# A list put ahead of the last own group, and work of rounds 3 to 5 moved, in a two-layer graph kernel on 8 cores

## The chip, the cores and the metric

The kernel runs on all 8 cores of one Trainium2 chip. The cores don't talk to each other; each reads its own copy of its inputs. The time is the device time of the slowest core in microseconds (us), less is better. Core 0 to 3 are one die, 4 to 7 the other.

## The reference

`x` is 4096 x 128, `adj` 4096 x 4096 with few ones (about 1 in 1000, symmetric, with a full diagonal).

```python
# layer 1: mean over the neighbours, a projection, a residual, a norm
a = (adj == 1).astype(x.dtype)
deg = jnp.sum(a, axis=1, keepdims=True)
x = layernorm(x + (a @ x / deg) @ W0.T + b0)
# layer 2: attention over the neighbours, a residual, a norm
Wh = x @ W1
f1, f2 = Wh @ a1, Wh @ a2
e = leaky_relu(f1[:, None] + f2[None, :], 0.2)
e = jnp.where(adj > 0, e, -9e15)
x = layernorm(x + elu(softmax(e, axis=1) @ Wh))
```

## The kernel before

Each core owns 512 nodes (4 own tiles of 128). Layer 2 needs layer 1's result for the own nodes and for all nodes that they reach. So the kernel has an own part and then rounds.

**The own part.** SyncE streams `x` transposed and then 8 own groups (columns of `adj` for the own nodes, 1 MB each) into 5 slots of `arena`. TensorE projects `x` (line 638) and sums each own group (line 652, 16 matmuls) from `own01`, an 8-bit copy that VectorE makes (line 895), for the last group ScalarE in two passes (lines 510 and 513). VectorE and ScalarE also find which other nodes are reached. `flag_nodes` marks them, `number_slots` on TensorE numbers them, `place_nodes` on VectorE lays out where each goes (lines 925 to 949, the last in four pieces), `list_nodes` on TensorE turns that into a list (line 671, 28 matmuls), and `index_nodes` writes `index` (lines 957 and 959). All this is done once early for the first two groups, and once in full. `mask` of the own tiles (line 982) is made from the last own group's data.

**Chunks.** A chunk is 128 reached nodes. `gather(k)` on GpSimd fetches their records by `index` with two indirect DMAs, `rec_first` (line 414) and `rec_rest` (line 416). There are 5 slots: 0 and 1 in `early_rec`, 2 to 4 in `arena`, where the own groups lay. Chunks 0 and 1 can be gathered from the early list; the branches of line 443 fetch those that were not. Chunk k + 5 is gathered in round k.

**Round r** works on chunk r. VectorE makes `a01` in two halves (lines 1027 and 1033; the second waits for `rec_rest`) and the chunk's mask. TensorE turns `a01` in two halves (`turn`, line 731), ScalarE copies each half to `a01t` (`front`, line 553), TensorE sums it (`aggregate`, line 745, 32 matmuls, by groups q = 0 to 7) and between the groups projects tiles of earlier rounds (`chain_turn` line 712 and `chain_project` line 718). VectorE sums up, GpSimd takes the root, ScalarE scales. From round 4 on there are scores: ScalarE makes `excess` (line 562), VectorE `masked` (line 1068), and TensorE attends the tile (`attend`, line 763). They need `e1_rows`, made once in round 3: VectorE scales `ident` by `f1` (line 1091), TensorE multiplies by ones (line 783), ScalarE takes the exponential (line 573). Each engine runs its own program in the order written; only semaphores tie them. 12 rounds run here, then the tail: the last tiles are attended in two pieces, and the output is normed and written.

Of the kernel before, what the change touches and what calls it, by code (L numbers as in the profile page):

```python
# [58 lines left out]
CHAIN_AT = ((1, 3), (5, 7))  # L59
EARLY = 2  # L60
# [25 lines left out]
OWN_FRONT = FIRST_SCORES + 2  # L86
# [8 lines left out]
def build(nc, xt, own_t, x_own, rec_first, rec_rest, w0t, b0, w1_all, out):  # L95
    ctx = ExitStack()
    with ctx:
# [3 lines left out]
        def sem(name):  # L101
            return ctx.enter_context(nc.semaphore(name))
# [167 lines left out]
        f2a_ready = sem("f2a_ready")  # L270
        from_one_ready, own01_end_ready = sem("from_one_ready"), sem("own01_end_ready")
# [71 lines left out]
        def own_tiles(r):  # L343
            return [c for c in range(OT) if r == OWN_FRONT + c // 2]

# [42 lines left out]
        def _(pool):  # L388
# [39 lines left out]
            def first_gathers():  # L428
                pool.wait_ge(norm_consts, 2)
                pool.wait_ge(small_landed, 16)  # L430
                pool.wait_ge(b_rows_ready, 1)
                nc.gpsimd.tensor_tensor(xb_own[:], x_own_sb[:], b_rows[:].rearrange("p (t f) -> p t f", t=1).to_broadcast(
                    [P, OT, F]), ALU.add).then_inc(xb_own_ready, 1)
                pool.wait_ge(early_counted, 1)
                pool.wait_ge(index_ready, 1)
                n_early = pool.value_load(early_chunks[0:1, 0:1], min_val=0, max_val=EARLY_GROUPS * NB)
                for k in range(EARLY):
                    with pool.If(n_early > k):
                        pool.wait_ge(own_landed[(NQ - 3) % IN_SLOTS], 16 * ((NQ - 3) // IN_SLOTS + 1))
                        gather(k, early_index)  # L440
                pool.wait_ge(index_ready, 2)
                for k in range(EARLY):
                    with pool.If(n_early < k + 1):
                        gather(k)

                pool.wait_ge(own01_ready, NQ - 1)
                pool.wait_ge(own01_end_ready, 1)
                pool.wait_ge(xw_made, NQ)
                pool.wait_ge(mask_ready, OT)
                for k in range(EARLY, REC_SLOTS):  # L450
                    gather(k)
# [30 lines left out]
        def _(act):  # L482
# [63 lines left out]

            def front(k):

                for half, copied in enumerate((copied_first, copied_last)):
                    act.wait_ge(turned, 2 * k + 1 + half)  # L550
                    if k >= 2:
                        act.wait_ge(aggregated, k - 1)
                    nc.scalar.activation(a01t[:, k % 2, half * N // 8:(half + 1) * N // 8].bitcast(F32), ps[:, 2 + half, :],  # L553
                                         ACT.Copy).then_inc(copied, 1)
# [10 lines left out]
            def round_of(r, count, n):  # L565
                last = OT + count - 1
                for c in there(scores_of(r), count):
                    excess(c, pieces(c, last)[-1])
                if r < count:
                    front(r)  # L570
                if r == FIRST_SCORES - 1:
                    act.wait_ge(f1_rows_made, 1)
                    nc.scalar.activation(e1_rows[:], f1_rows_ps, ACT.Exp, scale=1 - ALPHA).then_inc(e1_rows_ready, 1)
                for c in there(chains_of(r), count):
                    chain_project(c)
# [54 lines left out]
        def _(pe):  # L630
# [44 lines left out]
            def own_part():  # L675
# [16 lines left out]
                for i in range(NQ - 1):  # L692
# [6 lines left out]
                    own_group(i)  # L699
                own_group(NQ - 1)  # L700
                list_nodes(1, NK, NK)
# [34 lines left out]
            def aggregate(k):  # L736

                chains = list(zip(chains_of(k), CHAIN_AT))
# [17 lines left out]
            def attend(c, first, last):  # L756

                pe.wait_ge(prob_ready, c + 1)
                for t in range(OT):
# [10 lines left out]
            def round_of(r, count, n):  # L770
                first = 0

                def attend_own():
                    for c in own_tiles(r):
                        attend(c, first, OT + count - 1)

                if r < count:
                    turn(r, attend_own)
                if r == FIRST_SCORES - 1:
# [4 lines left out]
                    mm.then_inc(f1_rows_made, 1)  # L784
                attended = [c for c in there(scores_of(r - 1), count) if c >= OT]
# [9 lines left out]
                if r < count:  # L795
                    aggregate(r)

# [41 lines left out]
        def _(dve):  # L839
# [123 lines left out]
            def own_part():  # L963
# [16 lines left out]
                flag_nodes(1, NK)  # L980
                dve.wait_ge(own_landed[(NQ - 1) % IN_SLOTS], 16 * ((NQ - 1) // IN_SLOTS + 1))
# [3 lines left out]
                place_nodes(1, NK, NK)  # L985
# [63 lines left out]
            def weigh(c, cols=slice(0, OWN)):  # L1049
# [4 lines left out]
                if c >= 2:  # L1054
                    dve.wait_ge(prob_ready, c - 1)
                nc.vector.tensor_scalar(weight[:, c % 2, cols], e1_rows[:, cols], e2[:, c:c + 1], e2a[:, c:c + 1],
                                        ALU.mult, ALU.max).then_inc(weight_ready, 1)
# [13 lines left out]
            def scores(c, last):  # L1071
# [4 lines left out]
                else:  # L1076
                    first, second = pieces(c, last)
                    weigh(c, first)
                    dve.wait_ge(weight_ready, c + 2)
                    nc.vector.tensor_tensor(prob_of(c)[:, first], weight[:, c % 2, first], mask[:, c, first],  # L1080
                                            ALU.mult).then_inc(prob_ready, 1)
                    masked(c, second, prob_end_ready)
                    far_parts(last)

            def round_of(r, count, n):
                if r < count:
                    binary(r)
                if r == FIRST_SCORES - 1:
                    dve.wait_ge(wh_copied, OT)
                    for t in range(OT):  # L1090
                        nc.vector.tensor_scalar(f1_diag[:, t], ident[:], f1[:, t:t + 1], None, ALU.mult).then_inc(
                            f1_diag_ready, 1)
# [161 lines left out]
```

## Time and profile before

| | us |
|---|---|
| three runs | 153.2, 153.89, 159.63 (median 153.89) |
| profiled execution, its own time | 154.19 |
| its span on the slowest core (core 3) | 152.4 |
| spans of the 8 cores | 146.6 to 152.4 |

On core 3 TensorE is busy for 116.7 us (77% of the span), VectorE for 118.2 (78%), ScalarE for 69.8 and GpSimd for 62.8. 38.78 MB move by DMA, 27.32 of them in the gathers. The chain that ended last is DMA for 31%, TensorE for 21% and GpSimd for 17%. Two things are to be kept apart in these rows: how long an instruction ran, and the idle time ahead of it, which stands in brackets with what ended it.

### The profile page before, as it was taken

How to read it: one execution, taken by the hardware profiler on the slowest of the kernel's cores; microseconds unless marked ns; L12 is line 12 of the kernel's file. 1: busy time of each engine (PE TensorE's matmuls, PEld its weight loads, DVE VectorE, ACT ScalarE, POOL GpSimd, SP SyncE). 2: the span in 40 equal slices, each digit the busy share in tenths (PEclk: the TensorE clock that was granted, in tenths of full speed). 3: DMA queues.
4: the chain of work that ended last, by engine and by line, in shares of the span. 5: the costliest groups of instructions: out<-in, count | busy, mean ns of one | idle time of the engine just before them, and what ended most of it. 6: DMA issues, size and time to landing. Idle time of an engine off the chain costs nothing.

```text
span 152.4 us, 2747 instructions; the slowest of 8 cores (146.6 to 152.4 us)
## 1 busy us (share of the span) xinstructions
PE 116.7 (77%) x905; PEld 101.1 (66%) x905; DVE 118.2 (78%) x302; ACT 69.8 (46%) x190; POOL 62.8 (41%) x68
## 2 busy tenths in 40 slices
PE   0092699888839299979299599999999899995700
PEld 0092599667628177868288487989988889984600
DVE  5149599899792799999673879969797989817792
ACT  3000499776660021565335555664264343645411
POOL 4000300018500678899886097985504033411011
PEclk9998558999986758999869789999999999999975
DMA  2999999999999859999999999999999950000001
GB/s 80 244 276 325 361 327 329 337 329 320 292 299 316 331 160 294 275 296 331 310 340 337 341 322 354 318 343 309 359 349 340 329 224 6 0 0 0 0 2 69
DMA packets 5928, 38.78 MB, mean 254 GB/s; under 512 B 845, under 2 KB 1358, under 8 KB 1998
## 3 DMA queue, kind: packets, MB, share of 16 engines
q0 software_dynamic: 3456, 27.32, 54.5%
q1 hardware_dynamic: 2160, 10.95, 22.4%
q10 hardware_dynamic: 290, 0.26, 0.5%
q8 instruction: 9, 0.15, 0.4%
q14 instruction: 13, 0.11, 0.3%
HBM read 40.04 MB, written 0.26 MB: 264 GB/s over the span
## 4 chain that ended last, share of the span: by engine, by line
DMA 31%; PE 21%; POOL 17%; issue 13%; DVE 9%; ACT 6%; SPq 1%; POOLq 1%; DVEq 0%; ACTq 0%
DMA arena<-rec_rest,index 17%; DMA arena<-xt 7%; POOL arena L414 6%; DMA arena<-own_t 6%; PE ps L745 6%; PE ps L638 4%; PE ps L652 3%; POOL xb L458 3%; PE ps L763 3%; POOL arena L416 3%; POOL early_rec L416 2%; PE ps L731 2%; ACT a L510 1%; ACT own L513 1%; PE ps L671 1%
## 5 line engine op out<-in xcount | busy, mean ns | idle before, releaser
L745 PE MATMUL ps<-xparts,a01t 128*128 128x257 f16 x384 | 52.4, 289 | 2.5 <-ACT a01t L553 2.3
L745 PEld LDWEIGHTS ps<-xparts,a01t 128*128 128x128 fp8e5 x384 | 39.4, 103 | 10.1 <-issue 3.2
L424 POOL TENSOR_TENSOR rstd<-vare,minus_half 128x1 f32<-128x1 f32 x16 | 19.6, 1226 | 32.1 <-DVE vare L1015 32.1
L553 ACT ACTIVATE a01t<-ps 128x512 f32<-128x512 f32 x24 | 13.8, 598 | 23.5 <-PE ps L731 23.3
L731 PE MATMUL ps<-ident,a 128*128 128x128 f32 x96 | 15.1, 292 | 6.7 <-DVE a L1033 4.3
L652 PE MATMUL ps<-xparts,own 128*128 128x257 f16 x128 | 16.9, 290 | 4.4 <-ACT own L513 2.7
L638 PE MATMUL ps<-w0t_sb,arena 128*128 128x128 f32 x64 | 12.8, 383 | 8.6 <-DMA arena<-xt 7.4
L638 PEld LDWEIGHTS ps<-w0t_sb,arena 128*128 128x128 f32 x64 | 12.2, 293 | 9.0 <-issue 8.9
L652 PEld LDWEIGHTS ps<-xparts,own 128*128 128x128 fp8e5 x128 | 12.7, 103 | 7.6 <-ACT own L513 3.0
L731 PEld LDWEIGHTS ps<-ident,a 128*128 128x128 f32 x96 | 11.5, 149 | 8.3 <-DVE a L1033 5.8
L414 POOL DMA_INDIRECT arena<-rec_first,index x6 | 11.1, 1848 | 11.5 <-issue 11.5
L503 ACT ACTIVATE a<-arena 128x512 int8<-128x512 int32 x21 | 13.0, 628 | 3.5 <-DMA arena<-own_t 3.5
L1033 DVE TENSOR_SCALAR a<-arena 128x2048 fp8e5<-128x2048 int32 x6 | 8.3, 1389 | 5.5 <-DMA arena<-rec_rest,index 5.5
L562 ACT ACTIVATE weights<-e_rows,e2s 128x512 f32<-128x512 f32 (+1 forms) x16 | 12.3, 802 | 0.2
L763 PE MATMUL ps<-whs,weights 128*128 128x129 f32 x96 | 12.1, 276 | 0.2 <-DVE weights L1080 0.2
L1068 DVE SCALAR_TENSOR_TENSOR weights<-weights,e2s,mask 128x512 f32<-128x512 f32 (+1 forms) x12 | 8.6, 740 | 4.1 <-ACT weights L562 4.0
L763 PEld LDWEIGHTS ps<-whs,weights 128*128 128x128 f32 x96 | 11.3, 192 | 0.4 <-DVE weights L1080 0.4
L534 ACT ACTIVATE x1t<-ps 128x128 f32<-128x128 f32 x16 | 4.4, 278 | 15.2 <-PE ps L712 14.5
L538 ACT ACTIVATE e2s<-ps,rstd 128x2 f32<-128x2 f32 x16 | 4.2, 263 | 13.7 <-PE ps L718 12.0
L414 POOL DMA_INDIRECT early_rec<-rec_first,early_index x2 | 3.3, 1630 | 17.0 <-DMA arena<-own_t 16.7
L862 DVE TENSOR_REDUCE x_top<-arena 128x1 f32<-128x1024 f32 x4 | 4.8, 1217 | 5.6 <-issue 5.4
L895 DVE TENSOR_SCALAR own<-arena 128x2048 int8<-128x2048 int32 x7 | 8.8, 1253 | 0.0
(138 smaller groups left out, 210.0 us busy)
## 6 DMA issues: line engine op xcount, KB each, us to landing
arena<-own_t SPq DMA_DIRECT2D x8, 1024.0 KB, 17.1
arena<-xt SPq DMA_DIRECT2D x4, 512.0 KB, 8.9
x_own_sb<-x_own SPq DMA_DIRECT2D x1, 256.0 KB, 10.5
w_all_sb<-w_all ACTq DMA_DIRECT2D x1, 129.0 KB, 4.2
out<-arena SPq DMA_DIRECT2D x1, 128.0 KB, 1.8
out<-arena ACTq DMA_DIRECT2D x1, 128.0 KB, 2.0
arena<-rec_first,index POOLq DMA_INDIRECT x6
arena<-rec_rest,index POOLq DMA_INDIRECT x6, 23.6
```

What stands on the lines that cost most here:

```text
L414: pool.indirect_dma_start(rec_in(k)[:, 0:REC_FIRST], None, rec_first[:, :], where, **bound).then_inc(rec_landed[s], 16)
L424: nc.gpsimd.tensor_tensor(rstd[:, c % OT:c % OT + 1], vare[:, c % OT:c % OT + 1], minus_half[:, 0:1], ALU.pow).then_inc(rstd_ready, 1)
L503: nc.scalar.activation(junk[:, b], own_in[:, i % IN_SLOTS, b], ACT.Relu, accum_out=reach[:, (q - 1) * NB + b:(q - 1) * NB + b + 1]).then_i ...
L553: nc.scalar.activation(a01t[:, k % 2, half * N // 8:(half + 1) * N // 8].bitcast(F32), ps[:, 2 + half, :], ACT.Copy).then_inc(copied, 1)
L562: nc.scalar.activation(weight[:, c % 2, cols], e1_rows[:, cols], ACT.Relu, bias=e2a_minus[:, c:c + 1], scale=e2[:, c:c + 1]).then_inc(weig ...
L638: mm = nc.tensor.matmul(ps[:, XW_BANK + q % XW_BANKS, b * F:(b + 1) * F], xt_sb[:, (q * NB + b) * P:(q * NB + b + 1) * P], w0t_sb[:], star ...
L652: mm = nc.tensor.matmul(ps[:, OWN_BANKS[c], 0:XW], own01[:, q * NB + b, c * P:(c + 1) * P].bitcast(F8), xparts[:, q * NB + b, :], start=(i ...
L731: mm = nc.tensor.transpose(ps[:, 2 + half, j * P:(j + 1) * P], words[:, j * P:(j + 1) * P], ident[:])
L745: mm = nc.tensor.matmul(ps[:, 4 + k % 2, 0:XW], a01t_tiles[:, k % 2, q, :, b], xparts[:, q * NB + b, :], start=(q == 0 and b == 0), stop=( ...
L763: mm = nc.tensor.matmul(att_ps(t), prob_of(c)[:, t * P:(t + 1) * P], whs[:, c, :], start=(c == first and t % ATT == 0), stop=(c == last), ...
L895: nc.vector.tensor_scalar(own01[:, q * NB:(q + 1) * NB, :].rearrange("p b i -> p (b i)"), own_in[:, i % IN_SLOTS].rearrange("p b i -> p (b ...
L1068: nc.vector.scalar_tensor_tensor(prob_of(c)[:, cols], weight[:, c % 2, cols], e2a[:, c:c + 1], mask[:, c, cols], ALU.add, ALU.mult).then_i ...
```

## The change

Four parts.

1. **The list.** TensorE lists the nodes before the last own group instead of behind it. VectorE places the nodes before it makes the own tiles' mask. GpSimd gathers chunk 2 first, behind all the waits for the own part, and then looks at the two branches for early chunks.
2. **Own scores' rows.** The four scalings of `ident` by `f1` go from VectorE to ScalarE (`f1_part`), the four products go between the two halves of round 3's turn (`make_f1_rows` in `between`), and the exponential between ScalarE's two copies of that round (`e1_part`). In round 4 ScalarE copies the turned chunk before the excesses, and the one tile that is projected in round 4's sums is turned at group 5 and projected at 7 (`CHAIN_LATE`).
3. **Own tiles.** Tiles 0 and 1 are attended behind the sums of round 4, 2 and 3 behind those of round 5, instead of between the halves of the turns of rounds 6 and 7.
4. **The end.** The last tile's first piece, which VectorE weighs itself, has a semaphore of its own, `weighed_end`. TensorE waits for `wh_copied` before it attends the last tile.

```diff
+CHAIN_LATE = ((5, 7),)
-OWN_FRONT = FIRST_SCORES + 2
         def own_tiles(r):
-            return [c for c in range(OT) if r == OWN_FRONT + c // 2]
+            return [c for c in scores_of(r) if c < OT]
...
# GpSimd, first_gathers
                 pool.wait_ge(index_ready, 2)
-                for k in range(EARLY):
-                    with pool.If(n_early < k + 1):
-                        gather(k)
-
                 pool.wait_ge(own01_ready, NQ - 1)
                 pool.wait_ge(own01_end_ready, 1)
                 pool.wait_ge(xw_made, NQ)
                 pool.wait_ge(mask_ready, OT)
-                for k in range(EARLY, REC_SLOTS):
+                gather(EARLY)
+                for k in range(EARLY):
+                    with pool.If(n_early < k + 1):
+                        gather(k)
+                for k in range(EARLY + 1, REC_SLOTS):
                     gather(k)
...
# ScalarE
+            def f1_part():
+                act.wait_ge(wh_copied, OT)
+                for t in range(OT):
+                    nc.scalar.activation(f1_diag[:, t], ident[:], ACT.Copy, scale=f1[:, t:t + 1]).then_inc(f1_diag_ready, 1)
+
+            def e1_part():
+                act.wait_ge(f1_rows_made, 1)
+                nc.scalar.activation(e1_rows[:], f1_rows_ps, ACT.Exp, scale=1 - ALPHA).then_inc(e1_rows_ready, 1)
+
             def front(k):
                 for half, copied in enumerate((copied_first, copied_last)):
+                    if k == FIRST_SCORES - 1 and half == 1:
+                        e1_part()
...
             def round_of(r, count, n):
+                if r == FIRST_SCORES - 1:
+                    f1_part()
+                if r == FIRST_SCORES and r < count:
+                    front(r)
                 for c in there(scores_of(r), count):
                     excess(c, pieces(c, last)[-1])
-                if r < count:
+                if r < count and r != FIRST_SCORES:
                     front(r)
...
# TensorE
+                list_nodes(1, NK, NK)
                 own_group(NQ - 1)
-                list_nodes(1, NK, NK)
...
-                chains = list(zip(chains_of(k), CHAIN_AT))
+                chains = list(zip(chains_of(k), CHAIN_LATE if k == FIRST_SCORES else CHAIN_AT))
...
                 pe.wait_ge(prob_ready, c + 1)
+                if c == last:
+                    pe.wait_ge(wh_copied, c + 1)
...
                 if r < count:
-                    turn(r, attend_own)
-                if r == FIRST_SCORES - 1:
+                    turn(r, between)
+                elif r == FIRST_SCORES - 1:
+                    make_f1_rows()
...
                 if r < count:
                     aggregate(r)
+                for c in own_tiles(r):
+                    attend(c, first, OT + count - 1)
...
# VectorE
                 flag_nodes(1, NK)
+                place_nodes(1, NK, NK)
                 dve.wait_ge(own_landed[(NQ - 1) % IN_SLOTS], 16 * ((NQ - 1) // IN_SLOTS + 1))
                 nc.vector.tensor_scalar(mask[:, 0:OT, :].rearrange("p t i -> p (t i)"),
...
-                place_nodes(1, NK, NK)
                 index_nodes(1, NK)
...
# VectorE, the last tile
-                                        ALU.mult, ALU.max).then_inc(weight_ready, 1)
+                                        ALU.mult, ALU.max).then_inc(weighed_end, 1)
...
                     weigh(c, first)
-                    dve.wait_ge(weight_ready, c + 2)
+                    dve.wait_ge(weighed_end, 1)
                     nc.vector.tensor_tensor(prob_of(c)[:, first], weight[:, c % 2, first], mask[:, c, first],
                                             ALU.mult).then_inc(prob_ready, 1)
+                    dve.wait_ge(weight_ready, c + 1)
                     masked(c, second, prob_end_ready)
```

TensorE's program at the end of its own part, before. `own` is `own01`, and the matmuls from `weights` are the list.

```order
L663 MATMUL ps<-flag_cum,ones 128x1
L652 MATMUL ps<-xparts,own 128x257 x32
L671 MATMUL ps<-weights 128x28 x28
L294 TENSOR_LOAD chunks
L294 ISA x2
L731 MATMUL ps<-ident,a 128x128 x8
```

The same place in the changed kernel.

```order
L678 MATMUL ps<-flag_cum,ones 128x1
L667 MATMUL ps<-xparts,own 128x257 x16
L686 MATMUL ps<-weights 128x28 x28
L667 MATMUL ps<-xparts,own 128x257 x16
L295 TENSOR_LOAD chunks
L295 ISA x2
L746 MATMUL ps<-ident,a 128x128 x8
```

The 28 list matmuls have moved ahead of the last 16 of the own groups, and round 0's turn now stands right behind the own group.

TensorE's program from round 3's turn to round 5's, before: `x_own_sb` is `f1_diag`, `whs,own` an own tile that is attended (none of them here).

```order
L731 MATMUL ps<-ident,a 128x128 x8
L783 MATMUL ps<-x_own_sb,ones 128x128 x4
L745 MATMUL ps<-xparts,a01t 128x257 x8
...
L731 MATMUL ps<-ident,a 128x128 x8
L745 MATMUL ps<-xparts,a01t 128x257 x8
L712 MATMUL ps<-ident,y 128x128
L745 MATMUL ps<-xparts,a01t 128x257 x8
L718 MATMUL ps<-w_all_sb,x1t 128x131
L745 MATMUL ps<-xparts,a01t 128x257 x16
L731 MATMUL ps<-ident,a 128x128 x8
```

The same stretch in the changed kernel.

```order
L746 MATMUL ps<-ident,a 128x128 x4
L794 MATMUL ps<-x_own_sb,ones 128x128 x4
L746 MATMUL ps<-ident,a 128x128 x4
...
L746 MATMUL ps<-ident,a 128x128 x8
L760 MATMUL ps<-xparts,a01t 128x257 x24
L727 MATMUL ps<-ident,y 128x128
L760 MATMUL ps<-xparts,a01t 128x257 x8
L733 MATMUL ps<-w_all_sb,x1t 128x131
L780 MATMUL ps<-whs,own 128x129 x8
L746 MATMUL ps<-ident,a 128x128 x8
```

The rows' products stand between the halves of round 3's turn, round 4's tile is projected late, and two own tiles are attended before round 5's turn.

## Rows read from the trace of the kernel before

**Rows 1.** Spans of the cores: us from first to last instruction, mean granted clock.

```profile
core 0: 149.1 us, clock 0.912
core 1: 151.4 us, clock 0.891
...
core 3: 152.4 us, clock 0.893
core 4: 152.2 us, clock 0.925
...
core 7: 150.1 us, clock 0.902
```

**Rows 2.** Stretch 50 to 60 us by core; the last two numbers are DMA share, GB/s.

```profile
core 0: us, PE busy (x) PEld busy (x) DVE busy (x) ACT busy (x) POOL busy (x), PEclk, DMA share, GB/s
50.00:60.00 10.00, 9.33 (x65) 7.53 (x65) 9.51 (x33) 2.56 (x5) 8.28 (x9) 0.77 1.03 377
...
core 1: us, PE busy (x) PEld busy (x) DVE busy (x) ACT busy (x) POOL busy (x), PEclk, DMA share, GB/s
50.00:60.00 10.00, 8.68 (x50) 6.63 (x51) 9.59 (x28) 2.03 (x4) 8.63 (x7) 0.66 0.70 231
...
core 3: us, PE busy (x) PEld busy (x) DVE busy (x) ACT busy (x) POOL busy (x), PEclk, DMA share, GB/s
50.00:60.00 10.00, 7.72 (x42) 5.89 (x43) 9.14 (x24) 1.19 (x2) 7.70 (x5) 0.66 0.76 250
...
core 4: us, PE busy (x) PEld busy (x) DVE busy (x) ACT busy (x) POOL busy (x), PEclk, DMA share, GB/s
50.00:60.00 10.00, 7.27 (x48) 5.70 (x47) 8.61 (x24) 1.19 (x2) 6.94 (x5) 0.62 0.58 195
...
core 7: us, PE busy (x) PEld busy (x) DVE busy (x) ACT busy (x) POOL busy (x), PEclk, DMA share, GB/s
50.00:60.00 10.00, 9.75 (x61) 7.65 (x62) 9.46 (x33) 1.96 (x4) 8.45 (x10) 0.71 1.00 336
```

**Rows 3.** Timeline, core 3, GpSimd: start, us, engine, line, instruction [idle before <-releaser].

```profile
51.06 2.40 POOL L414 DMA_INDIRECT arena<-rec_first,index  x1 [10.75 <-issue]
```

**Rows 4.** Timeline, core 3, VectorE: the own tiles' mask and the index.

```profile
40.38 1.23 DVE L982 TENSOR_SCALAR mask<-arena 128x2048 fp8e5<-128x2048 int32 x1 [0.81 <-DMA arena<-own_t]
...
49.58 0.18 DVE L957 SCALAR_TENSOR_TENSOR index<-ps,beyond 128x23 uint32<-128x23 f32 x1 [2.75 <-PE ps L671]
```

**Rows 5.** Timeline, core 3, TensorE: the last own group and the list.

```profile
44.40 3.41 PE L652 MATMUL ps<-xparts,own 128*128 128x257 f16 x16 [2.72 <-ACT own L513]
47.60 1.94 PE L671 MATMUL ps<-weights 128*128 128x28 f16 x28
```

**Rows 6.** Timeline, core 3, VectorE: second halves of chunk 3 and of chunk 9.

```profile
73.91 1.23 DVE L1033 TENSOR_SCALAR a<-arena 128x2048 fp8e5<-128x2048 int32 x1 [1.58 <-DMA arena<-rec_rest,index]
...
118.01 1.23 DVE L1033 TENSOR_SCALAR a<-arena 128x2048 fp8e5<-128x2048 int32 x1 [0.78 <-DMA arena<-rec_rest,index]
```

**Rows 7.** Timeline, VectorE: core 0's chunk 10, then core 7's chunk 11.

```profile
120.12 1.23 DVE L1033 TENSOR_SCALAR a<-early_rec 128x2048 fp8e5<-128x2048 int32 x1 [0.57 <-DMA early_rec<-rec_rest,index]
...
126.61 1.23 DVE L1033 TENSOR_SCALAR a<-early_rec 128x2048 fp8e5<-128x2048 int32 x1 [0.34 <-DMA early_rec<-rec_rest,index]
```

**Rows 8.** Timeline, core 3, TensorE: round 3's rows, sums of rounds 4 and 5, attending.

```profile
75.98 2.07 PE L783 MATMUL ps<-x_own_sb,ones 128*128 128x128 f32 x8
...
85.57 1.85 PE L745 MATMUL ps<-xparts,a01t 128*128 128x257 f16 x8 [1.96 <-ACT a01t L553]
...
92.50 1.06 PE L745 MATMUL ps<-xparts,a01t 128*128 128x257 f16 x8 [0.34 <-ACT a01t L553]
...
96.86 1.95 PE L763 MATMUL ps<-whs,own 128*128 128x129 f32 x16
```

**Rows 9.** Timeline, core 3: the last tile's product on VectorE, its attending on TensorE.

```profile
142.34 0.42 DVE L1080 TENSOR_TENSOR weights<-weights,mask 128x256 f32<-128x256 f32 x1 [0.56 <-ACT weights L562]
...
142.82 1.16 PE L763 MATMUL ps<-whs,weights 128*128 128x129 f32 x8 [0.16 <-DVE weights L1080]
```

More of the change, by code:

```diff
@@ L270, in build @@
         f2a_ready = sem("f2a_ready")
+        weighed_end = sem("weighed_end")
         from_one_ready, own01_end_ready = sem("from_one_ready"), sem("own01_end_ready")
@@ L566, in round_of @@
                 last = OT + count - 1
+                if r == FIRST_SCORES - 1:
+                    f1_part()
+                if r == FIRST_SCORES and r < count:
+                    front(r)
                 for c in there(scores_of(r), count):
                     excess(c, pieces(c, last)[-1])
-                if r < count:
+                if r < count and r != FIRST_SCORES:
                     front(r)
-                if r == FIRST_SCORES - 1:
-                    act.wait_ge(f1_rows_made, 1)
-                    nc.scalar.activation(e1_rows[:], f1_rows_ps, ACT.Exp, scale=1 - ALPHA).then_inc(e1_rows_ready, 1)
+                elif r == FIRST_SCORES - 1:
+                    e1_part()
                 for c in there(chains_of(r), count):
@@ L771, in round_of, with make_f1_rows @@
                 first = 0
[L773 to L777, printed above, removed]
-                    turn(r, attend_own)
-                if r == FIRST_SCORES - 1:
+                def make_f1_rows():
                     pe.wait_ge(f1_diag_ready, OT)
@@ L784, in round_of, with between @@
                     mm.then_inc(f1_rows_made, 1)
+                def between():
+                    if r == FIRST_SCORES - 1:
+                        make_f1_rows()
+                if r < count:
+                    turn(r, between)
+                elif r == FIRST_SCORES - 1:
+                    make_f1_rows()
                 attended = [c for c in there(scores_of(r - 1), count) if c >= OT]
@@ L1087, in round_of @@
                     binary(r)
[L1088 to L1092, printed above, removed]
                 for c in there(scores_of(r), count):
```

## The prediction

> **What bounds the kernel now.** I read four things in this order: the spans of the cores, the work of the DMA engines while the first gathers begin, what VectorE waits for in the rounds, and the end.
>
> The time is that of the slowest core. Core 3 takes 152.4 us, core 4 152.2, core 1 151.4, core 7 150.1 and core 0 149.1 [rows 1]. So a gain on one core counts only down to the next one.
>
> From 50 to 60 us the 16 DMA engines of core 3 are busy for 0.76 of the time, those of core 1 for 0.70 and of core 4 for 0.58, while cores 0 and 7 stay at 1.00 or above [rows 2]. Three cores therefore let their engines stand for 2.4, 3.0 and 4.2 us. The cause is the list of reached nodes: core 3's first gather with the full index is issued at 51.06 us [rows 3], after the index was written at 49.58 [rows 4]; by then the two early gathers have nearly landed.
>
> In the rounds VectorE waits for `rec_rest`, the second part of each gathered chunk. On core 3 it starts on chunk 3's at 73.91 us after a wait of 1.58 and on chunk 9's at 118.01 after 0.78 [rows 6]. That is 44.1 us for six chunks, 7.35 us each. A chunk is 128 x 4736 words of 4 bytes, 2.42 MB, and at the 336 GB/s that core 7 moves with full engines [rows 2] it takes 7.2 us. The rounds go at the pace of the stream. On core 0 chunk 10 still waits 0.57 us for it, on core 7 chunk 11 still 0.34 [rows 7]; behind these TensorE and VectorE run through to the end. So what matters is when the stream reaches chunks 9 to 11.
>
> **The list ahead of the last own group.** Before, on core 3, VectorE made the mask of the own tiles at 40.38 us, once the last own group had landed (1.23 us), and then placed the nodes until 46.83 (the index at 49.58 less its wait of 2.75) [rows 4]: 46.83 - 41.61 = 5.2 us. TensorE ran the last own group from 44.40 for 3.41 us and then 28 list products for 1.94 us [rows 5]; that is what the index waited for. Now placing starts behind the slot numbers. The mask waited 0.81 us for its data, so VectorE was free at 39.57; with 0.3 us for the three small products, placing runs from 39.9 to 45.1. The products follow it group by group and end some 0.4 us later, under the mask (45.1 to 46.4). The index comes at about 46.6 instead of 49.6, 3.0 us earlier. GpSimd also issues chunk 2 ahead of the two branches for early chunks, which saves at most the 1.48 us between index and issue [rows 3, 4] and at least nothing; I take 0.4. The first gather moves from 51.06 to about 47.6, 3.4 us. That is more than the 2.4 us that core 3's engines stand, so its stream has no hole left. Cores 1 and 4 have the same shape; their holes of 3.0 and 4.2 us close too or leave some tenths. The last own group goes behind the list, to about 45.4 to 48.8, one microsecond later than before; VectorE needs its sums only after round 0's two halves (from 47.5, 1.2 us each and a mask), so that is hidden. Without this cover it would cost 1 us.
>
> What the closed hole is worth is bounded from below by nothing (a queue that fills later) and from above by the whole hole. I take the whole, since every later chunk up to 9 waits for the stream: core 3 -2.4, core 1 -3.0, core 4 -4.2.
>
> **What the neighbour pays.** Cores 0 and 1 together move 377 + 231 = 608 GB/s from 50 to 60 us, and core 0 alone 377, 41 more than core 7's 336 [rows 2]. I read this as two cores that share a source: core 0 went faster because core 1 stood. With core 1's hole closed core 0 loses 41 GB/s x 10 us = 0.41 MB, and at 336 GB/s that is 1.2 us. The bounds are 0 (the 377 is core 0's own) and 1.4. Since its chunk 10 still waits for the stream, core 0 goes from 149.1 to 150.3.
> The Trainium skill, HBM Reference, section Specifications (TRN2), says that two cores of a pair share one domain's bandwidth, about 358 GB/s each when both stream and about 425 alone. The trace agrees in direction (336 against 377); by the page's figures core 0 would lose 67 GB/s for the 3.0 us of core 1's hole, an estimate of 0.6 us in place of 1.2.
>
> **The own scores' rows between round 3's turns.** Four scalings leave VectorE for ScalarE and four products (`f1_rows_ps`) go between the two halves of round 3's turn, where TensorE stands for the DMA. Before, these products took 2.07 us behind the turn, at 75.98 [rows 8]. In round 4 ScalarE now copies the turned chunk before it makes the two own excesses; TensorE had waited 1.96 us for those copies, and then ran 8 products in 1.85 us, where it takes 1.06 a round later [rows 8]: the slower of its two clocks. VectorE waits about 1 us longer for its excesses. TensorE gains 2 + 2 + up to 2 us in rounds 3 and 4. But chunk 4 to chunk 9 come at the stream's pace, and a freed slot is only of use when the queue runs dry, which it doesn't. I count nothing for the end; if the engines set the pace it would be 4 to 6 us.
>
> **Own tiles behind the sums of rounds 4 and 5.** The same 16 products, 1.95 us [rows 8], twice, run two rounds earlier. Their sum is nothing; it takes 3.9 us of work out of rounds 6 and 7, so that TensorE waits for the stream there instead. The chain of round 4's tile is turned at group 5 instead of 1, some 2 us later, and is used three rounds on.
>
> **A semaphore for the end.** VectorE no longer waits 0.56 us for ScalarE's half before its own product [rows 9]. But TensorE stood only 0.16 us for it [rows 9], so at most 0.2 us is gained. I take 0.1.
>
> **The sum.** Core 3: 152.4 - 2.4 - 0.1 = 149.9. Core 4: 147.9. Core 1: 148.3. Core 7 has no hole: 150.0. Core 0: 150.2. The slowest of 8 with three of them within 0.3 us will be about 150.4, 2.0 below 152.4. The profiled execution's time is 154.19, 1.8 above its span, so 152.2; the median of the runs shown is 153.89, 0.3 lower. I say 152.0.
>
> **The rivals.**
> 1. The engines set the pace. For it: the products of line 783, the wait of 1.96 us and the slow products behind it all stand between two chunks on TensorE [rows 8]. Against it: VectorE waits for the DMA in chunks 3 to 9 on core 3, and on core 7 even in chunk 11 [rows 6, 7]. Then core 7 too gains some 4 us, and core 3 3.0 + 4: span 147, time about 148.8.
> 2. The neighbour pays nothing and round 3 to 5 help a little: slowest core 149.3, time 151.0 or less; the boundary to faster by 2% is 150.8.
> 3. The hole isn't closed but moves, as the stream is one queue and the same bytes wait for slots, or a core that had none runs longer by as much: 153.3 to 154.3. For it: only three of eight cores have a hole.
> 4. Slower, by TensorE's clock. Lighter rounds 6 to 8 let TensorE wait 1 to 2.5 us for each chunk. After its wait of 1.96 us in round 4 it ran slow [rows 8]. One slow stretch of 16 products costs 2 x (1.85 - 1.06) = 1.6 us, if it falls in rounds 9 to 11, whose products end the kernel. In rounds 6 to 8 it is hidden by the stream. It decides from two stretches on: 152.0 + 3.2 = 155.2. Against it: chunk 9 made core 3 wait only 0.78 us on VectorE, too short for a fall.
>
> **How the numbers follow.** The forecast (151.3 to 153.0) has 0.52. Rival 1 has 0.08, rival 2 0.16, rival 3 0.18, rival 4 0.06. The predicted time is the forecast's. The range for 8 in 10 takes rivals 2 and 3 in: 150.4 to 154.2. Faster by over 2% means under 150.8: rival 1 and most of rival 2, 0.22. Slower by over 2% is over 157.0: a part of rival 4, 0.03. Within 2%: 0.75. Two per cent is about what a measurement of this kernel can tell from no change.
>
> **What would show it.** Right: on cores 1, 3 and 4 the DMA share from 50 to 60 us is 0.95 or more; the index is written at about 46.6 us on core 3; core 0's rate in that stretch falls to about 335 to 350 GB/s; VectorE still waits for `rec_rest` up to chunk 9 or 10 on most cores; TensorE is idle for more than 1 us in rounds 6 and 7; round 4's wait of 1.96 us is gone. Wrong: no DMA waits of VectorE behind round 4 (rival 1), DMA shares still at 0.7 (rival 3), or slow matmul rows of line 745's kind behind chunk 9 (rival 4).

## The result and the profile after

The changed kernel takes 152.14 us (152.03 to 152.37); the kernel before takes 153.89. The ratio is 0.9859, with a 95% interval of 0.9821 to 0.9898. The forecast was 152.0. The profiled execution took 152.14 us. Ratios in this document leave out executions in which one die's cores run slower together or that took over 1.5% more than the fastest.

The cores, in the profile after:

```profile
core 0: 148.5 us, clock 0.926
core 1: 148.6 us, clock 0.898
core 2: 148.8 us, clock 0.943
core 3: 147.5 us, clock 0.957
core 4: 150.4 us, clock 0.946
core 5: 147.3 us, clock 0.932
core 6: 148.0 us, clock 0.969
core 7: 148.1 us, clock 0.945
```

Beside [rows 1] core 3 gained 4.9 us, core 1 2.8, core 7 2.0 and core 4 1.8. Cores 5 and 6, early before, are 0.7 and 0.4 later.

The stretch 50 to 60 us, in columns as in [rows 2]:

```profile
core 0: us, PE busy (x) PEld busy (x) DVE busy (x) ACT busy (x) POOL busy (x), PEclk, DMA share, GB/s
50.00:60.00 10.00, 8.45 (x74) 7.10 (x72) 9.46 (x33) 3.27 (x11) 8.57 (x9) 1.00 1.00 337
core 1: us, PE busy (x) PEld busy (x) DVE busy (x) ACT busy (x) POOL busy (x), PEclk, DMA share, GB/s
50.00:60.00 10.00, 8.74 (x77) 7.52 (x76) 9.26 (x31) 3.40 (x11) 8.55 (x9) 0.99 1.00 331
core 3: us, PE busy (x) PEld busy (x) DVE busy (x) ACT busy (x) POOL busy (x), PEclk, DMA share, GB/s
50.00:60.00 10.00, 8.73 (x76) 7.35 (x75) 9.52 (x32) 3.32 (x11) 8.45 (x10) 1.00 1.00 324
core 4: us, PE busy (x) PEld busy (x) DVE busy (x) ACT busy (x) POOL busy (x), PEclk, DMA share, GB/s
50.00:60.00 10.00, 8.02 (x68) 6.75 (x69) 9.38 (x33) 2.71 (x7) 8.27 (x10) 1.00 1.00 328
```

The holes are gone: 1.00 on cores 1, 3 and 4, where it was 0.70, 0.76 and 0.58. Core 0 fell from 377 to 337 GB/s. Why they are gone stands in the timeline of core 3, TensorE's list products, VectorE's mask and index, and GpSimd's first gather:

```profile
44.50 0.64 PE L686 MATMUL ps<-weights 128*128 128x28 f16 x7 [0.18 <-DVE weights L971]
...
44.29 1.21 DVE L1005 TENSOR_SCALAR mask<-arena 128x2048 fp8e5<-128x2048 int32 x1
45.42 0.16 DVE L979 SCALAR_TENSOR_TENSOR index<-ps,beyond 128x23 uint32<-128x23 f32 x1
...
46.30 2.75 POOL L415 DMA_INDIRECT arena<-rec_first,index  x1 [6.85 <-DVE index L981]
```

Against [rows 3, 4] the index is written 4.2 us earlier (45.42 for 49.58) and the first gather is issued 4.8 us earlier (46.30 for 51.06). The index follows the mask at once, where VectorE had waited 2.75 us. From the start of the index's row to the issue GpSimd takes 0.88 us, where it took 1.48.

The hole reached core 3's TensorE at chunk 3: before the change it stood 2.73 us for the second half:

```profile
75.19 0.97 PE L731 MATMUL ps<-ident,a 128*128 128x128 f32 x4 [2.73 <-DVE a L1033]
```

Core 3's chunk 3 and chunk 9 on VectorE after the change, against [rows 6]:

```profile
68.30 1.23 DVE L1055 TENSOR_SCALAR a<-arena 128x2048 fp8e5<-128x2048 int32 x1 [0.36 <-DMA arena<-rec_rest,index]
...
113.38 1.23 DVE L1055 TENSOR_SCALAR a<-arena 128x2048 fp8e5<-128x2048 int32 x1 [1.61 <-DMA arena<-rec_rest,index]
```

Chunk 3 is 5.6 us earlier, chunk 9 4.6. The six chunks now take 45.1 us, 7.5 each, and VectorE waits 1.61 us for the last. Core 0's chunk 10, on the other side [rows 7], is 0.85 us later:

```profile
120.97 1.23 DVE L1055 TENSOR_SCALAR a<-early_rec 128x2048 fp8e5<-128x2048 int32 x1 [0.58 <-DMA early_rec<-rec_rest,index]
```

Last, the end on TensorE: first core 4, then core 0, both after.

```profile
136.45 0.33 PE L727 MATMUL ps<-ident,y 128*128 128x128 f32 x1 [1.39 <-DVE y L1039]
137.15 0.53 PE L733 MATMUL ps<-w_all_sb,x1t 128*128 128x131 f32 x2 [0.37 <-ACT x1t L535]
137.48 4.48 PE L780 MATMUL ps<-whs,weights 128*128 128x129 f32 x24
...
137.09 2.88 PE L780 MATMUL ps<-whs,weights 128*128 128x129 f32 x24
```

The same 24 products take 4.48 us on core 4 and 2.88 us on the seven others. On core 4 the granted clock is 0.50 (1.2 GHz) from 137.5 us to about 140.6 and 1.00 (2.4 GHz) ahead of that and behind it; on core 0 it is 1.00 throughout. I call this a slow tail. Core 4 is the slowest core by 1.6 us, which is this difference. Before, it was cores 0 and 7 that had the slow tail, and neither was among the three slowest.

### The profile page after: what moved, and what is told of

It is laid out like the page before. It is cut to its first block, busy times and chain, and to the rows that moved or that the text cites. A ratio compares the mean times of both kernels' runs of the same rounds, so it can differ in the third digit from the quotient of the medians.

```text
span 150.4 us, 2748 instructions; the slowest of 8 cores (147.3 to 150.4 us)
## 1 busy us (share of the span) xinstructions
PE 116.4 (77%) x905; PEld 101.7 (68%) x905; DVE 117.3 (78%) x298; ACT 71.0 (47%) x194; POOL 61.5 (41%) x68
## 4 chain that ended last, share of the span: by engine, by line
DMA 31%; PE 23%; DVE 19%; issue 13%; POOL 5%; ACT 3%; SPq 2%; POOLq 0%; DVEq 0%; ACTq 0%
DMA arena<-rec_rest,index 25%; PE ps L760 8%; DMA arena<-xt 6%; PE ps L780 5%; PE ps L653 4%; DVE weights L971 3%; DVE own L917 3%; PE ps L746 2%; SPq L358 2%; POOL arena L415 2%; DVE a L1055 2%; POOL arena L417 2%; DVE reach L924 2%; DVE xparts L910 1%; PE ps L667 1%
## 5 line engine op out<-in xcount | busy, mean ns | idle before, releaser
L760 PE MATMUL ps<-xparts,a01t 128*128 128x257 f16 x384 | 49.7, 279 | 0.8 <-ACT a01t L565 0.8
L760 PEld LDWEIGHTS ps<-xparts,a01t 128*128 128x128 fp8e5 x384 | 38.1, 100 | 6.7 <-issue 1.2
L425 POOL TENSOR_TENSOR rstd<-vare,minus_half 128x1 f32<-128x1 f32 x16 | 20.9, 1307 | 33.1 <-DVE vare L1037 33.1
L653 PE MATMUL ps<-w0t_sb,arena 128*128 128x128 f32 x64 | 14.4, 416 | 7.4 <-DMA arena<-xt 6.3
L653 PEld LDWEIGHTS ps<-w0t_sb,arena 128*128 128x128 f32 x64 | 13.6, 322 | 7.9 <-issue 7.9
L746 PEld LDWEIGHTS ps<-ident,a 128*128 128x128 f32 x96 | 10.6, 141 | 9.7 <-DVE a L1055 6.6
L780 PE MATMUL ps<-whs,weights 128*128 128x129 f32 x96 | 13.5, 299 | 0.0
L415 POOL DMA_INDIRECT arena<-rec_first,index x6 | 10.1, 1689 | 7.7 <-DVE index L981 6.8
L780 PEld LDWEIGHTS ps<-whs,weights 128*128 128x128 f32 x96 | 12.9, 215 | 0.0
L493 ACT ACTIVATE xparts<-ps,xw_scale 128x512 f16<-128x512 f32 x8 | 5.2, 689 | 10.0 <-DVE xw_scale L903 10.0
```

Source lines behind the costliest of these rows:

```text
L415: pool.indirect_dma_start(rec_in(k)[:, 0:REC_FIRST], None, rec_first[:, :], where, **bound).then_inc(rec_landed[s], 16)
L425: nc.gpsimd.tensor_tensor(rstd[:, c % OT:c % OT + 1], vare[:, c % OT:c % OT + 1], minus_half[:, 0:1], ALU.pow).then_inc(rstd_ready, 1)
L653: mm = nc.tensor.matmul(ps[:, XW_BANK + q % XW_BANKS, b * F:(b + 1) * F], xt_sb[:, (q * NB + b) * P:(q * NB + b + 1) * P], w0t_sb[:], star ...
L746: mm = nc.tensor.transpose(ps[:, 2 + half, j * P:(j + 1) * P], words[:, j * P:(j + 1) * P], ident[:])
L760: mm = nc.tensor.matmul(ps[:, 4 + k % 2, 0:XW], a01t_tiles[:, k % 2, q, :, b], xparts[:, q * NB + b, :], start=(q == 0 and b == 0), stop=( ...
L780: mm = nc.tensor.matmul(att_ps(t), prob_of(c)[:, t * P:(t + 1) * P], whs[:, c, :], start=(c == first and t % ATT == 0), stop=(c == last), ...
```

## The experiments

Each part of the list's move against the rest of the change came first. **list_only** is the kernel before with the list's part and GpSimd's order alone:

```diff
-                own_group(NQ - 1)
                 list_nodes(1, NK, NK)
+                own_group(NQ - 1)
```

with `place_nodes` ahead of the mask and `gather(EARLY)` ahead of the branches, as in the change.

> The kernel before with the list's part alone (list products ahead of the last own group, the own tiles' mask behind placing, chunk 2 gathered ahead of the branches). Stream theory: this is the whole gain; the holes of the DMA engines from 50 to 60 us close on all cores (share 0.97 or more), ratio to before 0.985 to 0.990. Rival, the engines of rounds 3 to 5 carry part of it: ratio 0.993 or more here, the rest missing.

152.03 us, ratio 0.9896 (0.986 to 0.9933). Core 3 from 50 to 60 us (core 1: 1.01 and 325):

```profile
core 3: us, PE busy (x) PEld busy (x) DVE busy (x) ACT busy (x) POOL busy (x), PEclk, DMA share, GB/s
50.00:60.00 10.00, 9.05 (x78) 7.51 (x76) 9.58 (x31) 3.33 (x11) 8.62 (x9) 1.00 1.00 329
```

The hole closes. By the middle values the ratio holds 1.0 of the 1.4% that the whole change gains, so about three quarters; the intervals (0.7 to 1.4% here) don't tell it from all.

**no_list** is the changed kernel with that part undone (the same lines the other way), so that only the moves of rounds 3 to 5 and the end's semaphore stay.

> The changed kernel with the list's part undone: rows between round 3's turns, own tiles behind the sums, the end's semaphore stay. Stream theory: ratio to before 0.997 to 1.000, some cores again with a DMA share of 0.6 to 0.8 from 50 to 60 us; the wait of 1.96 us in round 4 is gone and nothing comes of it. Rival, the engines set the pace: 0.990 or less.

Ratio 1.0054 (1.0006 to 1.0102): nothing gained, and if anything half a per cent lost, which lies beyond the 0.997 to 1.000 that I expected and stays unexplained. The holes are back, on core 3 and likewise on cores 1, 4 and 6 (DMA shares of 0.84 and 0.85):

```profile
core 3: us, PE busy (x) PEld busy (x) DVE busy (x) ACT busy (x) POOL busy (x), PEclk, DMA share, GB/s
50.00:60.00 10.00, 9.33 (x58) 7.12 (x57) 9.55 (x33) 2.28 (x4) 8.62 (x9) 0.69 0.84 256
```

**odd_skip** takes the stream from the odd cores, to see whether two cores share a source:

```diff
-  scalar_tensor_tensor(index[:, REC_SLOTS:most], index_ps[...], float(CENTRE), ...)
+  dve.wait_ge(centre_landed, 16)
+  scalar_tensor_tensor(index[:, REC_SLOTS:most], index_ps[...], centre_sb[:], ...)
+  centre=np.full((P, 1), CENTRE + (2 * N if core % 2 else 0), np.float32)
```

> The changed kernel in which the odd cores' gathers of chunks 5 to 11 find every index out of bounds, so that they move nothing and those cores compute with old chunks; the even cores do all their work. Theory, two cores share one source of bandwidth: from 90 to 100 us cores 0, 2, 4 and 6 move 370 GB/s or more in place of 320 to 343, and end 3 us or more sooner than 148.0 to 150.4. Rival, each core has its own limit: 320 to 345 GB/s and the same spans within 0.5 us.

Cores 0 and 1 from 90 to 100 us:

```profile
core 0: us, PE busy (x) PEld busy (x) DVE busy (x) ACT busy (x) POOL busy (x), PEclk, DMA share, GB/s
90.00:100.00 10.00, 9.66 (x88) 8.90 (x87) 9.72 (x25) 4.62 (x11) 8.66 (x9) 1.00 1.01 421
core 1: us, PE busy (x) PEld busy (x) DVE busy (x) ACT busy (x) POOL busy (x), PEclk, DMA share, GB/s
90.00:100.00 10.00, 9.66 (x88) 8.69 (x86) 9.72 (x24) 5.53 (x16) 8.96 (x8) 1.00 0.03 3
```

With its neighbour silent core 0 moves 421 GB/s, with both streaming about 330. So the two share a source. The even cores end at 142.8 to 146.0 us, 2.8 to 5.7 sooner than in the changed kernel. The Trainium skill, HBM Reference, section Specifications (TRN2), gives about 425 alone and 358 each; the runs agree on the first and stay below the second. The odd cores, for which chunks 5 to 11 move nothing (they compute with old data), still take 142.4 to 147.6 us. So behind the stream, close by, stands a second bound: the engines themselves.

That called for a stream made lighter with the engines' work unchanged. From chunk `REC_SLOTS` (5) on only half of each second part is gathered, and the engines compute the rest from what lay in the slot before, in four kernels: **before_light**, **list_only_light**, **no_list_light** and **after_light**.

```diff
+  cols, rest = (HALF // 2, rec_short) if k >= REC_SLOTS else (HALF, rec_rest)
-  indirect_dma_start(rec_in(k)[:, REC_FIRST:REC], None, rec_rest[:, :], where, ...)
+  indirect_dma_start(rec_in(k)[:, REC_FIRST:REC_FIRST + cols], None, rest[:, :], where, ...)
```

> The kernel before, lightened in the same way. If the moves of rounds 3 to 5 save work only where the stream doesn't cover it, the changed kernel's lead grows here: before, lightened, 150.5 to 152, 2 to 4 us behind the changed kernel lightened, of which the list is at most 3. If those moves are worth nothing in any case, the lead is about 2 us as with the full stream or as large as the earlier start of 3 us.

> The changed kernel in which the second part of chunks 5 to 11 is gathered to half its width (1024 of 2048 columns, the rest of the slot keeps older data), 3.7 MB or 11 us less for the stream. Stream theory: VectorE's waits for the second halves of chunks 6 to 11 go, TensorE and VectorE set the pace, the time falls by about 3 us to 148.5 to 149.5. Rival, the engines set the pace already: within 0.5 us of the changed kernel.

> The list's part alone, with the second part of chunks 5 to 11 gathered to half its width. With the light stream the kernel before took 154.7 us and the changed one 149.5, 5.2 us apart. If the engines' work in rounds 3 to 5 is worth something once the stream doesn't cover it, this lands between, at 151 to 153. Rival, the list is all of it in any case: 149.5 within 1 us.

> The changed kernel with the list's part undone, with the light stream. If the moves of rounds 3 to 5 are worth 2 to 3 us under a light stream: 151.5 to 153. Rival, they are worth nothing in any case: 154 to 155.

Ratios to the kernel before, with the full stream and with the lighter one:

| | full stream | lighter stream |
|---|---|---|
| neither | 1 | 0.997 (153.5 against 154.0, two of four runs, no interval) |
| list only | 0.990 (0.986 to 0.993) | 0.977 (0.969 to 0.985) |
| rounds 3 to 5 and the end only | 1.005 (1.001 to 1.010) | 0.973 (0.966 to 0.979) |
| all (changed kernel) | 0.986 (0.982 to 0.990) | 0.975 (0.966 to 0.984) |

A lighter stream alone brings the slowest core next to nothing: the four runs of before_light took 152.4, 154.66, 154.75 and 154.85 us, where 150.5 to 152 was expected. With either part of the change the kernel is 2 to 3% faster than before (no_list_light, at 150.2 us, more than I expected of it). Whether both bring more than one stays open: the intervals overlap, but the profiled executions took 147.5 us with both and 150.6 and 150.4 with the list and with the moves alone. The moves of rounds 3 to 5, worth nothing with the full stream, are worth some 2.4% there; as before_light has no interval, that size is rough. Core 7 is the slowest core of before_light, at 152.9 us. Its TensorE, with all idle time between 75 and 100 us; behind it there is none of over 0.1 us until the last tiles:

```profile
75.36 1.12 PE L732 MATMUL ps<-ident,a 128*128 128x128 f32 x4 [3.27 <-DVE a L1034]
...
86.97 1.06 PE L746 MATMUL ps<-xparts,a01t 128*128 128x257 f16 x8 [1.96 <-ACT a01t L554]
...
93.90 1.06 PE L746 MATMUL ps<-xparts,a01t 128*128 128x257 f16 x8 [0.34 <-ACT a01t L554]
```

Its stream has a hole (DMA share 0.74 from 50 to 60 us), so TensorE waits 3.27 us for chunk 3, and is then without a pause for the stream: late because it began late, and then held by its own work. Part of that work ran at the slower clock: from 70 to 100 us core 7's mean granted clock is 0.83, and from the turn of chunk 3's second half (75.36) to the last tile's first product (141.19) it takes 65.8 us. Core 1, without a hole and at a clock of 1.00 there, waits 1.00 us for that half (69.85) and takes 62.1, and its span is 144.8 us. So the six cores of before_light with smaller holes or none (144.8 to 148.7 us) are ahead of the two with large ones (151.1 and 152.9, DMA shares of 0.72 and 0.74). The same view of core 3 in the kernel before reads alike. Between 78 and 138 us TensorE has only three idle times of over 0.1 us, the 1.96 us of [rows 8], the 0.34 us behind it, and this one:

```profile
119.29 0.66 PE L731 MATMUL ps<-ident,a 128*128 128x128 f32 x4 [0.40 <-DVE a L1033]
```

Only one of them is for the stream, in round 9. In the changed kernel core 3's TensorE waits for VectorE's chunk, and so for the stream, four times, 0.78 to 1.24 us each; the first and the last:

```profile
85.95 0.66 PE L746 MATMUL ps<-ident,a 128*128 128x128 f32 x4 [0.87 <-DVE a L1055]
...
114.66 0.66 PE L746 MATMUL ps<-ident,a 128*128 128x128 f32 x4 [1.24 <-DVE a L1055]
```

**list_mask_first** is list_only with `place_nodes` put back behind the mask, to tell VectorE's order from TensorE's:

```diff
-                place_nodes(1, NK, NK)
                 dve.wait_ge(own_landed[(NQ - 1) % IN_SLOTS], ...)
                 nc.vector.tensor_scalar(mask[:, 0:OT, :]...)
+                place_nodes(1, NK, NK)
```

> The list's part alone, but with the own tiles' mask left ahead of placing on VectorE. The mask waits for the last own group to land, 0.3 to 1.6 us, and takes 1.23, and stands behind placing now just as well ahead of the index. Theory, the order of the products on TensorE is most of the gain and the mask's move only takes the landing's wait away: the first gather is issued 0.3 to 1.6 us later than in the list's part alone, holes stay nearly closed (share 0.95 or more), ratio to before 0.988 to 0.993. Rival, the mask's move is what matters: ratio 0.997 or more.

Ratio 0.9838 (0.9787 to 0.9889), DMA shares of 0.97 to 1.01. Within the intervals the mask's place doesn't matter; the list ahead of the last own group on TensorE and GpSimd's order do it together. On core 3 the first brings the index from 49.58 to 46.92 us (0.7 of it is an earlier start of this execution, as the mask ahead of it begins at 39.67 us and not at 40.38), and the second the issue from 1.48 to 0.53 us behind it; no run has one without the other.

Then the tail. **fillers** adds products of constants, into a bank that nobody reads there, where TensorE stands still ahead of the last tile:

```diff
+            def fillers(count):
+                for _ in range(count):
+                    nc.tensor.matmul(ps[:, 2, 0:P], ones[:], ident[:], start=True, stop=True)
...
+                        if r == count + 1:
+                            fillers(11)
                         chain_turn(c)
+                        if r == count + 1:
+                            fillers(3)
```

> The changed kernel with 14 products into a free bank in the tail, 11 ahead of the last tile's turn and 3 behind it, so that TensorE isn't idle there. In the changed kernel's profile the last 24 attending products took 4.48 us on core 4, at the granted clock of 0.50, and 2.88 us on the other seven. Theory, idle time in the tail lets the clock fall on some core in most executions: no core shows 0.50 there, the 24 products take 2.9 us on all 8, and the slowest core ends 1.0 to 1.6 us sooner, ratio to before 0.975 to 0.980. Rival, the clock falls for work further back, or the fillers only delay: ratio 0.986 or more.

Ratio 0.9856 (0.9787 to 0.9924), short of the 0.975 to 0.980 expected. Core 0's end:

```profile
133.12 2.62 PE L789 MATMUL ps<-ident,ones 128*128 128x128 f32 x22
...
135.68 0.83 PE L789 MATMUL ps<-ident,ones 128*128 128x128 f32 x6
...
136.58 2.88 PE L780 MATMUL ps<-whs,weights 128*128 128x129 f32 x24
```

No core has a slow tail, but the fillers run over: 14 of them take 3.45 us where TensorE stood for 1.77, and on core 0 the span from the products ahead of them (132.00) to the last tile's (136.58) is 4.58 us instead of 3.71. Half of them, 6 and 1, make **fillers_short**, run beside the changed kernel once more, **after_again**.

> The changed kernel with 7 filler products in place of 14, 6 ahead of the last tile's turn and 1 behind. The 14 ran 3.3 us where TensorE had only 1.4 and 0.4 us of idle time and held up the last tile by 0.9 us on every core. Theory: 7 of them (1.55 us) fit into the idle time, the last 24 attending products take 2.9 us on every core, and the slowest core ends 1.0 to 1.6 us sooner than without fillers: ratio to before 0.975 to 0.980. Rival, so few don't hold the clock: some cores show 4.48 us again, ratio about 0.986.

> The changed kernel once more, beside the fillers on the same chip. Ratio to before 0.984 to 0.989. Theory of the tail's clock: one to four cores show 4.3 to 4.5 us for the last 24 attending products, others than core 4 alone. Rival, core 4 is a slow core: only core 4 again.

Core 0 of fillers_short:

```profile
134.15 1.50 PE L789 MATMUL ps<-ident,ones 128*128 128x128 f32 x12
...
135.87 0.39 PE L789 MATMUL ps<-ident,ones 128*128 128x128 f32 x2
...
136.73 2.88 PE L780 MATMUL ps<-whs,weights 128*128 128x129 f32 x24
```

These lie in the idle time (3.71 us from 133.02 to 136.73, as without them), and all eight cores run the last products in 2.88 or 2.89 us. fillers_short takes 151.02 us, ratio 0.9814 (0.9764 to 0.9865), again a little short of what was expected; after_again takes 151.7, ratio 0.9835 (0.9766 to 0.9904). In after_again's profile six of eight cores have the slow tail (4.26 to 4.48 us), more than the one to four that I expected, and core 4, which has it too, is not the slowest. The 0.7 us between the two lie within their intervals. So the same fillers went into the kernel before, with more runs (12): **before_fillers**.

> The kernel before with the 7 filler products in its tail. In its profile cores 0 and 7 had the slow tail, but the slowest were cores 3, 4 and 1, whose DMA engines had stood. Theory: no slow tail on any core, and the slowest core gains in part only, since in many executions a core with a hole and a slow tail is the slowest: ratio to before 0.990 to 0.998. Rival, the tail's clock is worth as much here as in the changed kernel (0.992 between the two there) or more: 0.992 or less. Rival, nothing: 0.999 or more.

Ratio 0.9923 (0.9886 to 0.9959), 152.6 against 154.0: a gain of 0.8%, its interval clear of 1, and no slow tail. fillers_short has the lowest middle value of the versions that compute the whole result; its interval overlaps those of the changed kernel.

Slow tails in the profiles of these versions, the lighter stream left aside: without fillers 2, 1, 5, 6, 1, 6 and 2 of eight cores (before, after, list_only, no_list, odd_skip, after_again, list_mask_first), with fillers none of 24. In six of the seven without fillers, all but the kernel before, the slowest core has one.

## Why the prediction was right, and where it was off

**The total** (152.0 for 152.14) came out, and so did its main cause: the hole. That it came out this closely was luck in part, as the sum was off on several cores and the slowest core was none of those I had expected (below). list_only brings most of the gain, no_list nothing. list_only and the changed kernel differ by some 0.5% (0.9896 against 0.9859 and 0.9835), which their intervals leave open.

**The list.** "3.0 us earlier" was 4.2 on core 3. Placing took what I had laid down, 5.25 us (39.04 to 44.29). But VectorE was done with the flags at 38.72 us, not at 39.57; that 0.85 goes with core 3's faster start in this execution (below), as no moved work lies ahead of it. The rest, 0.3 to 0.4, is that mask and index follow each other without a gap. On cores that started alike in both profiles the index came 3.3 us (core 1) and 3.9 us (core 4) earlier. GpSimd's order gave 0.6, not 0.4 (1.48 us between index and issue before, 0.88 now).

**The neighbour.** Core 0's rate fell from 377 to 337 as forecast, and odd_skip shows the shared source. But the price of 1.2 us isn't seen. Core 0 from 60 to 70 us, before and then after, in columns as in [rows 2]:

```profile
60.00:70.00 10.00, 8.52 (x71) 6.93 (x68) 9.38 (x26) 6.15 (x27) 9.15 (x9) 1.00 0.99 298
...
60.00:70.00 10.00, 7.16 (x58) 5.70 (x56) 8.87 (x22) 5.48 (x25) 9.17 (x10) 1.00 1.01 345
```

In the next ten microseconds core 0 is 47 GB/s faster than before, so from 50 to 70 us it moves as much in both (6.75 and 6.82 MB). Its chunk 10 still came 0.85 us later, against the 1.2 of my sum, but that can't be put down to the closed hole: the rows of 50 to 70 us show no loss, and core 0 also started more slowly in this execution (191 GB/s in the first 10 us for 201). The estimate from the figures of the Trainium skill, HBM Reference, section Specifications (TRN2), was 0.6 us; these rows don't bear it out either. The core's whole span still shrank by 0.6, since its tail was slow before and not after: 23.8 us from chunk 11 to the end for 22.4.

**"The rounds go at the pace of the stream"** fits the full stream: no_list gains nothing, and core 3's DMA engines are at 0.99 to 1.00 in every ten microseconds from 60 to 120 us before. But I read VectorE's waits [rows 6] and not TensorE's idle time, which is 0.40 us for the stream on core 3 in rounds 5 to 11. TensorE was nearly as late as the stream, and so a lighter stream brought before_light's slowest core nothing. The forecast's sign of more than 1 us of idle time on TensorE in rounds 6 and 7 fails on core 3 too: after the change it stands 0.34 us in round 6 and 0.95 in round 7. Rival 1's mechanism (engines set the pace) is real, but lies behind the stream by a small margin: without the odd cores' stream the spans are still 142 to 148 us.

**Core 3's gain** was mis-sized, 2.4 us for the hole and 0.1 for the end against 4.9. Its windows from 0 to 60 us and from 60 to 70 us, before and then after:

```profile
core 3: us, PE busy (x) PEld busy (x) DVE busy (x) ACT busy (x) POOL busy (x), PEclk, DMA share, GB/s
0.00:60.00 60.00, 40.94 (x282) 34.46 (x283) 45.92 (x108) 25.00 (x57) 16.25 (x23) 0.83 0.91 288
60.00:70.00 10.00, 8.97 (x77) 7.58 (x76) 9.48 (x32) 5.55 (x21) 8.96 (x11) 1.00 1.00 296
```

```profile
core 3: us, PE busy (x) PEld busy (x) DVE busy (x) ACT busy (x) POOL busy (x), PEclk, DMA share, GB/s
0.00:60.00 60.00, 44.55 (x325) 37.83 (x326) 49.70 (x123) 27.74 (x67) 20.37 (x29) 0.97 0.96 313
60.00:70.00 10.00, 6.70 (x54) 5.30 (x53) 9.25 (x25) 6.57 (x27) 9.44 (x9) 1.00 0.99 324
```

By 60 us core 3 has moved 25 GB/s x 60 us = 1.5 MB more, which at 324 GB/s is 4.6 us of stream; the hole itself is 74 x 10 = 0.74 MB of that, 2.3 us. From 60 to 70 us, with full engines, it moves another 0.28 MB more, 0.9 us. Chunk 9 came 4.6 us earlier. So the hole was priced rightly and the rest was left out: a slower stretch behind it (296, 305 and 295 GB/s on cores 3, 1 and 4 before, 324 to 336 after), 28 GB/s less from 40 to 50 us (307 for 335, 0.9 us), and a slower start, 185 GB/s in the first 10 us for 221 (1.1 us). The slower stretch belongs to the pair: before, cores 0, 2 and 5, each beside a core with a hole, also ran at 284 to 298 GB/s then, and cores 6 and 7, a pair without one, at 327 and 326; why it is so stays open. The slower start is no effect of the change, so that some 1.1 us of core 3's gain is this execution's luck: in both kernels some cores start at 183 to 201 and others at 211 to 226.

**"I count nothing"** for rounds 3 to 5 held with the full stream (no_list) and only there. The wait of 1.96 us went down to 0.56, the own products run as before:

```profile
69.84 2.03 PE L794 MATMUL ps<-x_own_sb,ones 128*128 128x128 f32 x8 [1.79 <-ACT x_own_sb L551]
...
78.77 2.86 PE L760 MATMUL ps<-xparts,a01t 128*128 128x257 f16 x24 [0.56 <-ACT a01t L565]
```

In round 3 a wait that I did not name took part of the place: TensorE stands 1.79 us for ScalarE's scalings.

**The end's semaphore**, "at most 0.2", was worth 0.4: from the first to the last attending product it was 3.27 us at full clock (140.71 to 143.98 on core 3), now 2.88. The wait showed as 0.16 before the last eight products, but these also took 1.16 us, where eight pieces of an unbroken row take 0.9 to 1.0. I had bounded it by the wait alone. On a core with a slow tail it gained nothing: there the 24 products ran unbroken before as well, in 4.48 us both times.

**The sum by cores** was the weakest step. It carried the slow tails of cores 0 and 7 over as if they belonged to these cores; the forecasts of 150.2 and 150.0 for them were 1.7 and 1.9 too high. Which cores have one changes from execution to execution. The slowest core, 150.4, matched my figure because another core, core 4, got the slow tail. Without it the slowest would have been 148.8. So the match was luck as to the cause. It was not a single execution's: the slowest core took 150.3 to 150.6 us in all five runs, though only one has a profile that shows why. Rival 4 had looked for a slow clock in rounds 9 to 11; it sits behind them, in the tail, before and after alike. That its price, 1.6 us for 16 products of another row, equals the 1.6 measured for these 24 is chance.

## What to carry to other kernels

Look at the idle time of every engine on the slowest cores: if the one behind the awaited transfer never stands, there are two bounds, and a saving on one of them can be worth nothing alone (ratios of 0.997 and 1.005 here) and something together (0.973). A hole in one core's transfers is cheap to find (DMA share by stretch) and its price can be tried by one swap of orders. With eight cores and the slowest one counted, a clock that falls in some cores' tails is felt in most executions (the slowest core had it in six of seven profiles). A few products of constants that fit in the idle time there are worth trying; too many hold up the work behind them (0.9 us here).

## What the runs showed of the hardware

Two idle times of TensorE, 1.40 and 0.37 us, with one product between them, are followed by half the clock on some cores and not on others of the same execution: 0.50 granted and 4.48 us for 24 products, against 1.00 and 2.88 us. With seven products in these gaps (six of them take 1.50 us) all cores ran the 24 at full speed, in the kernel before and in the changed one. In round 3 of the changed kernel, too, the length of the wait alone doesn't decide: behind 1.79 us core 3 takes 2.03 us for the rows' products, behind 2.08 us core 7 takes 1.16.

Closing a hole costs the neighbour less than the rate difference suggests. Core 0 loses 40 GB/s from 50 to 60 us and gains 47 from 60 to 70, since with the hole both cores of the pair ran slower behind it (298 and 305 GB/s). Alone, a core moves 421 GB/s (90 to 100 us), beside a streaming neighbour 324 to 337 (50 to 60 us).
